# ScalarE's turn re-ordered in a scan kernel: a logarithm, a copy and two more copies moved, and ten loads sent earlier

## The chip, the cores and the metric

The kernel runs on one core of one Trainium2 chip. The metric is the device time of one execution in microseconds. Three runs of the kernel before gave 1794.84 us as their median (1793.52 to 1795.32).

## The reference, cut to what matters

x has 8 x 1024 tokens of 256 numbers. It is normalised to xn, and the output is x + mamba(xn) + ffn(xn).

```
proj = xn @ W_in + b_in;  x_ssm, x_gate = split(proj)
x_conv = silu(causal depthwise conv of 4 taps(x_ssm))
B, C = split(x_conv @ W_bc + b_bc);  dt = softplus(x_conv @ W_dt + b_dt)
h = h * exp(dt * A) + (dt * x_conv) * B        # 16 states for each of 256 channels, along 1024 steps
y = sum over states(h * C) + x_conv * D
mamba = layernorm((y * silu(x_gate)) @ W_out + b_out + xn)
ffn: each token goes to its 2 best of 8 experts; an expert is
     gelu(layernorm(xn @ w1 + b1)) @ w2 + b2, then layernorm(weighted sum + xn)
```

Softplus is computed as max(v, 0) + ln(1 + exp(-|v|)); the logarithm of the change is this one. B and C are split into three bf16 parts (high, middle, lowest) that matmuls then add up.

## The kernel before, in words

There are three stages. The first (to about 304 us) normalises x, projects it, routes the tokens and scatters them sorted by expert to HBM. The second (304 to about 1590 us) is the scan loop with the experts woven into it. The third (from about 1664 us) is the closing stage: it adds x, the mamba rows and the expert rows, with two layer norms. Between the last two lies a tail of seven expert tiles without a scan.

**The loop** runs over 16 chunks of 512 tokens (loop variables b and half, c = 2b + half) and over 8 turns in each (pr, 0 to 7). Turn u = 8c + pr scans two states: scan0_of and scan1_of on VectorE. An even chunk (half 0) begins a sequence and scans its second state in one instruction (line 1418), an odd one in two (line 1422). Beside it turn u carries one expert tile of 128 tokens along a pipeline: up (line 1054), statistics and norm of the hidden layer (lines 1444, 1453), the root by Ln and Exp on ScalarE (lines 703, 705), transposes (1040), Gelu (714), down (1068), the copy of y out of PSUM (copy_y, 693), three turns behind, and GpSimd's scatter-add of y to expert_d (541). Every chunk but the last also prepares the next: convolution in turns 0 and 1, then projections named in TASKS ("bc", "dt0", "dt1", "gate0", "gate1") and the finishing of dt and of the parts of B.

The order on each engine is written out by hand; an engine runs its instructions strictly in that order, and semaphores tie the engines together. What matters here:

- **ScalarE, even turn:** two decays (671, 677), root, a task's copies, the other decay, copy_xT (686), copy_y, then the Gelu table load (722), Gelu of turn u-1, Gelu of turn u, and the load of the table for Exp and Ln (719). **Odd turn:** root, copy_xT, decays, copy_y, a task's copies. At the end of turn 5 came bc_middle (752, 753: B's middle part), soft_exp (783) and soft_ln (787).
- **VectorE, each turn:** scan0, then in some turns one item of the next chunk, scan1 and the rest. In turn 7 the items are bc_lowest (1489, waits for bc_middle) and finish_dt (1494, 1498, waits for soft_ln); in turn 1 it is the gate (1504).
- **TensorE:** in an even turn transpose_h(u) waits for Gelu(u-1), and transpose_x(u+2) waits for copy_y(u-3). Each turn ends with add_up (1089): sixteen transposes of the products that sum into y. scan0 of turn u waits for add_up of turn u-2 (sum_done).
- copy_xT(u+1) waits for the down projection of turn u-3 (y_ready), since both use the bank psX.
- **SP** issues the loads in one queue, turn by turn: B's rows (368), the next expert tile (393, 394), stores of mamba rows (401). After the loop it issued the last five expert tiles, the last mamba store, the gains of the closing stage (446) and then sixteen loads of 256 KB for its first eight slots: x and mamba rows (449). The loads of expert rows follow when all scatters have landed.

The buffers of the closing stage (ex, er0, er1) lie over those of the scan in the tensor area; ex covers what even chunks use and buffers that a chunk prepares early.

Of the kernel before, what the change touches and what calls it, by code (L numbers as in the profile page):

```python
# [23 lines left out]
BATCH, SEQ, DIM, STATE, TAPS = 8, 1024, 256, 16, 4  # L24
EXPERTS, HIDDEN = 8, 512
P = 128
EPS = 1e-5
KD = DIM // P
# [4 lines left out]
RING = 8  # L33
TILES = TOKENS // P
CHUNK = 512
TPC = CHUNK // P
CHUNKS = TOKENS // CHUNK
PAIRS = STATE // 2
SORTED = 2 * TILES + EXPERTS - 1
LAG = 3  # L40
AHEAD = 2
REGION = TILES + 1
FFN_TURNS = SORTED
MAMBA_TURNS = CHUNKS * PAIRS
# [9 lines left out]
BC_TAKEN = TASKS.index("bc") + 1  # L54
CONV_TURN = 1
DT_TAKEN = TASKS.index("dt1") + 1
END_BUFS = 4
END_RING = 8
CONSTS = 17 + 5


# [23 lines left out]
def build_program(nc, x, W_in, b_in, conv_w, conv_b, W_bc, b_bc, W_dt, b_dt, A_log, D_skip, W_out, b_out,  # L85
                  ln_g, ln_b, gate_w, w1, b1, ln1_g, ln1_b, w2, b2, fln_g, fln_b, out):
    x = x.rearrange("b t d -> (b t) d")
# [5 lines left out]
    mamba_d = nc.dram_tensor("mamba_d", [TOKENS, DIM], F32).ap()  # L93
# [7 lines left out]
    with ctx:  # L101
# [97 lines left out]

        ex, er0, er1 = ([end_area.take(2, DIM) for _ in range(END_RING)] for _ in range(3))  # L200
        eo = [end_area.take(2, DIM) for _ in range(END_BUFS)]
# [68 lines left out]
        S = {n: sem(n) for n in names}  # L270
# [34 lines left out]
        def _(sp):  # L305
# [93 lines left out]
            def store_mamba(c):  # L399
                sp.wait_ge(S["mo_copied"], 2 * c)  # L400
                sp.dma_start(mamba_d[(c - 1) * CHUNK:c * CHUNK, :].rearrange("(q p) d -> p q d", p=P),
                             mo_stage[:, :].rearrange("p (q d) -> p q d", d=DIM)).then_inc(S["mo_stored"], 16)

            sp.wait_ge(S["gate_ready"], 2)
            sp.wait_ge(S["zero_fill"], 16 * 2)
            load_ssm(1)
# [5 lines left out]
            for b in range(BATCH):  # L412
                for half in range(2):
                    for pr in range(PAIRS):
                        c = b * 2 + half
                        u = c * PAIRS + pr
                        more = c + 1 < CHUNKS
# [9 lines left out]
                        if pr == 0 and more:  # L427
                            sp.wait_ge(S["gate_ready"], 2 * c + 2)
                            load_chunk(c + 1)
            for t in range(MAMBA_TURNS + 2, FFN_TURNS):  # L430
                load_tile(t, t % RING)
            store_mamba(CHUNKS)


            sp.wait_ge(S["xT_loaded"], 16 * CHUNKS)
            sp.wait_ge(S["xpad_loaded"], 16 * CHUNKS)
            sp.wait_ge(S["gate_ready"], 2 * CHUNKS)
            sp.wait_ge(S["dt_ready"], 2 * CHUNKS)
            sp.wait_ge(S["seed_done"], CHUNKS)
            sp.wait_ge(S["dtx_ready"], CHUNKS)  # L440
            sp.wait_ge(S["y_gated"], CHUNKS)
            sp.wait_ge(S["exp0_done"], KD * MAMBA_TURNS)
            sp.wait_ge(S["exp1_done"], MAMBA_TURNS)
            sp.wait_ge(S["dbx_done"], CHUNKS * STATE + 2)
            for dst, src in end_loads:
                sp.dma_start(dst, src).then_inc(S["w_end"], 16)
            def load_part(k, q, dst, src):
                t0 = (k * END_RING + q) * (2 * P)
                sp.dma_start(dst[q], src[bass.ds(t0, 2 * P), :].rearrange("(n p) d -> p n d", p=P)).then_inc(S[f"ex_in{q}"], 16)

            def load_pair(k, q):

# [8 lines left out]
                             ).then_inc(S[f"e_store{q % END_BUFS}"], 16)  # L461

            ROUNDS = TILES // 2 // END_RING
            sp.wait_ge(S["mo_stored"], 16 * (END_RING * 2 // TPC))
            for q in range(END_RING):
                load_part(0, q, ex, x)
                load_part(0, q, er0, mamba_d)
            sp.wait_ge(S["xin_loaded"], 32 * FFN_TURNS)
            sp.wait_ge(S["y_stored"], 16 * FFN_TURNS)
            for q in range(END_RING):  # L470
# [119 lines left out]
        def _(act):  # L590
# [5 lines left out]

            act.wait_ge(S["pool_consts"], CONSTS)
            def root_of(j):
# [90 lines left out]
            def copy_y(t):  # L689
                act.wait_ge(S["y_ready"], t + 1)  # L690
                if t >= 2:
                    act.wait_ge(S["y_stored"], 16 * (t - 1))
                nc.scalar.activation(y_out[:, t % 2, :], psX[:, DIM:2 * DIM], ACT.Copy, scale=meta[:, t % RING, bass.ds(expert(t), 1)]  # L693
                                     ).then_inc(S["y_copied"], 1)
# [12 lines left out]
            def gelu(u):  # L707

                e = expert(u)
                act.wait_ge(S["hT_done"], u + 1)  # L710
                if u >= 3:
                    act.wait_ge(S["y_ready"], u - 2)
                for k in range(KH):
                    a = nc.scalar.activation(h_Ts[u % 3][:, k, :], hT_bank(u)[:, k * P:(k + 1) * P], ACT.Gelu,  # L714
                                             scale=g1_T[:, bass.ds(e * KH + k, 1)], bias=be1_T[:, bass.ds(e * KH + k, 1)])
                a.then_inc(S["gelu_done"], 1)
# [32 lines left out]
            def bc_middle(g, par):  # L749

                act.wait_ge(S["bc_rest_ready"], g + 1)
                nc.scalar.activation(bc_mid, bc_rest, ACT.Copy)
                nc.scalar.activation(bc_parts[par][BC:2 * BC, :], bc_rest[BC:2 * BC, :], ACT.Copy).then_inc(S["bc_mid_ready"], 1)
# [27 lines left out]
            def soft_exp(g):  # L781
                act.wait_ge(S["soft_taken"], 2 * g + 2)
                nc.scalar.activation(mid, mid, ACT.Exp, scale=-1.0).then_inc(S["soft_exp"], 1)

            def soft_ln(g):
                act.wait_ge(S["soft_exp"], g + 1)
                nc.scalar.activation(mid, mid, ACT.Ln, bias=1.0).then_inc(S["soft_ready"], 1)
# [19 lines left out]
            for b in range(BATCH):  # L807
                for half in range(2):
                    for pr in range(PAIRS):
                        c = b * 2 + half  # L810
                        u = c * PAIRS + pr
                        g, ahead = c + 1, 1 - half
                        state = [(pr * 2 + 2 + k) % STATE for k in range(2)]
                        par = half if pr < PAIRS - 1 else ahead
                        more, ended, go_on = g < CHUNKS, c > 0, u + 1 < MAMBA_TURNS
                        if pr % 2 == 1:
                            hidden_root(u)
                            copy_xT(u + 1)
                            if go_on:
                                decay0_of(u + 1, 0, state[0], g, par)  # L820
                                decay1_of(u + 1, state[1], par)
                                decay0_of(u + 1, 1, state[0], g, par)
                            if u >= LAG:
                                copy_y(u - LAG)
                            if TASKS[pr - 1] is not None and more:
                                take(TASKS[pr - 1], g, ahead)
                        else:
                            decay0_of(u + 1, 0, state[0], g, par)
                            decay1_of(u + 1, state[1], par)
                            hidden_root(u)  # L830
                            if pr == 0:
                                take("gate1", c, half)
                            elif pr == TASKS.index("out0") + 1:
                                if ended:
                                    take_out(c, 0, psT[:, :])
                            elif pr == TASKS.index("out1") + 1:
                                if ended:
                                    take_out(c, 1, psT[:, :])
                            elif more:
                                take(TASKS[pr - 1], g, ahead)  # L840
                            decay0_of(u + 1, 1, state[0], g, par)
                            copy_xT(u + 1)
                            if u >= LAG:
                                copy_y(u - LAG)
                            if pr == 0:
                                if ended:
                                    copy_sum(c)
                        if pr == BC_TAKEN + 2 and more:
                            bc_middle(g, ahead)
                        if pr == DT_TAKEN and more:  # L850
                            soft_exp(g)
                            soft_ln(g)
                        if pr % 2 == 0:
                            with_gelu()
                            if u > 0:
                                gelu(u - 1)
                            gelu(u)
                            with_exp()
                        if pr == PAIRS - 1 and g + 1 < CHUNKS:
                            first_tap(g + 1)  # L860
                        if pr == CONV_TURN:
                            gate_silu_of(c, half)
                            if more:
                                act.wait_ge(S["seed_done"], g)
                                conv_silu(g)
                            with_exp()
            a, b, c, d, e, f, last = range(MAMBA_TURNS, FFN_TURNS)
# [789 lines left out]
```

## Time and profile before

| what | value |
|---|---|
| median of three runs | 1794.84 us |
| the profiled execution | 1793.11 us, its span 1791.3 us |
| busy in the span: TensorE, VectorE, ScalarE, GpSimd | 1526.9, 1512.7, 1287.5, 1002.6 us |
| scan loop, 304 to 1590 us: VectorE, TensorE, ScalarE busy | 1224.6, 1183.5, 1039.7 of 1286.0 us, granted clock 0.99 |
| tail, 1590 to 1664 us: TensorE, ScalarE, VectorE busy | 53.1, 33.7, 11.0 of 74.0 us, granted clock 0.82 |
| closing stage, 1664 to 1791.3 us | DMA share 0.73, 228 GB/s |

Busy shares are means over these stages; what a change is worth is read from the stage, and there from which wait ends last. The table loads, 85 for Gelu's way back (line 719) and 68 for Gelu (line 722), take 1.28 us each. PE is TensorE's matmul row, DVE VectorE, ACT ScalarE, POOL GpSimd, SP the queue of loads and stores.

### The profile page before, as it was taken

The page shows a single profiled execution, that of the slowest core. Times are in us where ns is not written, and L with a number is a line of the kernel's source. Part 1 is how long each engine was busy: PE and PEld are TensorE (multiplying, and loading weights), DVE is VectorE, ACT ScalarE, POOL GpSimd, SP SyncE. Part 2 cuts the span into 40 slices and gives each one's busy share as a digit, 9 for nine tenths or more (in the row PEclk, how much of TensorE's full clock was granted, in tenths as well). Part 3 has the DMA queues.
Part 4 walks back from the last instruction along what each step waited for, and adds up shares of the span by engine and source line. Part 5 has one row for each costly group of instructions (what it writes and reads, how often), then busy time and mean ns, then how long its engine had stood idle before and what let it go on. Part 6 is the DMA issues. An engine that isn't in the chain of part 4 may idle for free.

```text
span 1791.3 us, 27917 instructions
## 1 busy us (share of the span) xinstructions
PE 1526.9 (85%) x6796; PEld 949.7 (53%) x6796; DVE 1512.7 (84%) x2454; ACT 1287.5 (72%) x2425; POOL 1002.6 (56%) x585
## 2 busy tenths in 40 slices
PE   5666656999999898989999999989898999997688
PEld 4453523556556555656556556556565565654232
DVE  6544447999999999999999999999999999951797
ACT  3433336878887787878887877878788878854587
POOL 3645474656656565656666665657566666632233
PEclk9666677999999999999999999999999999998799
DMA  7975483234343343333343433333343333325695
GB/s 239 292 281 194 153 292 119 70 97 112 88 110 84 96 102 104 91 106 89 95 106 93 110 88 96 100 97 92 100 102 96 94 89 89 88 52 133 193 297 169
DMA packets 178468, 228.34 MB, mean 127 GB/s; under 512 B 45967, under 2 KB 145048, under 8 KB 178331
## 3 DMA queue, kind: packets, MB, share of 16 engines
q1 hardware_dynamic: 137422, 166.02, 30.7%
q0 software_dynamic: 25584, 35.54, 10.9%
q10 hardware_dynamic: 15328, 25.20, 3.9%
q8 instruction: 58, 0.95, 0.2%
q14 instruction: 76, 0.62, 0.1%
HBM read 146.17 MB, written 80.53 MB: 127 GB/s over the span
## 4 chain that ended last, share of the span: by engine, by line
DVE 28%; PE 26%; issue 13%; ACT 13%; ACTq 2%; DMA 2%; POOL 1%; DVEq 0%; SPq 0%; POOLq 0%
PE psX L1068 6%; DVE area L1409 6%; PE psY L1089 5%; DVE area L1418 4%; DVE area L1422 4%; PE psH L1054 3%; DVE area L1439 3%; ACT area L677 2%; PE psT L1116 2%; ACT h_T L714 2%; DVE more L1474 2%; DMA expert_d<-y_out,meta 2%; PE psT L1040 2%; PE psT L1146 2%; ACTq L698 2%
## 5 line engine op out<-in xcount | busy, mean ns | idle before, releaser
L557 POOL TENSOR_TENSOR area<-area,more 128x1024 f32<-128x1024 f32 x256 | 600.2, 2363 | 488.5 <-DVE area L1418 250.1
L1439 DVE TENSOR_TENSOR area<-area,psD 128x1024 f32<-128x1024 f32 x256 | 310.2, 1212 | 0.4 <-issue 0.2
L1054 PE MATMUL psH<-w_sb,ffn_xT 128*128 x524 | 255.5, 610 | 43.2 <-DVE area L1453 38.0
L541 POOL DMA_INDIRECT expert_d<-y_out,meta x135 | 220.7, 1635 | 81.0 <-ACT y_out L693 33.0
L1089 PE MATMUL psY<-ident,area 128*128 128x128 f32 x2048 | 252.3, 277 | 0.0
L1089 PEld LDWEIGHTS psY<-ident,area 128*128 128x128 f32 x2048 | 223.7, 142 | 13.7 <-issue 0.4
L677 ACT ACTIVATE area<-area,A_sb 128x512 f32<-128x512 f32 x256 | 170.3, 714 | 80.3 <-DVE area L1422 43.5
L528 POOL DMA_INDIRECT sorted_x<-area,place x128 | 128.2, 1001 | 127.6 <-DVE place L1387 90.8
L1068 PE MATMUL psX<-w_sb,h_T 128*128 x720 | 187.8, 407 | 10.9 <-issue 8.7
L671 ACT ACTIVATE psD<-area,A_sb 128x512 f32<-128x512 f32 x256 | 175.0, 684 | 11.3 <-POOL area L548 4.8
L1054 PEld LDWEIGHTS psH<-w_sb,ffn_xT 128*128 128x128 f32 x524 | 92.4, 192 | 143.4 <-issue 143.2
L1068 PEld LDWEIGHTS psX<-w_sb,h_T 128*128 128x128 f32 x720 | 138.1, 199 | 53.5 <-issue 35.3
L714 ACT ACTIVATE h_T<-psT,be_T,g_T 128x128 f32<-128x128 f32 x352 | 132.6, 457 | 41.3 <-PE psT L1040 40.7
L1409 DVE TENSOR_TENSOR_SCAN area<-psD,h_last,area 128x512 f32<-128x512 f32 x128 | 157.0, 1268 | 4.2 <-PE psY L1089 4.0
L1422 DVE TENSOR_TENSOR_SCAN area<-area,h_last 128x512 f32<-128x512 f32 x128 | 156.3, 1262 | 0.0
L1409 DVE TENSOR_TENSOR_SCAN area<-psD,area 128x512 f32<-128x512 f32 x128 | 149.2, 1208 | 7.3 <-POOL area L557 4.8
L1418 DVE TENSOR_TENSOR_SCAN area<-area 128x1025 f32<-128x1025 f32 x64 | 145.6, 2275 | 0.0
L719 ACT ACT_TABLE_LOAD x85 | 109.1, 1283 | 1.5
L703 ACT ACTIVATE hln<-hmv,eps_col 128x1 f32<-128x1 f32 x135 | 38.9, 288 | 96.5 <-DVE hmv L1447 96.0
L967 PE MATMUL psX<-gate_sb,w_sb 128*128 128x8 f32 x256 | 55.1, 330 | 62.0 <-ACT w_sb L613 59.9
L1444 DVE BATCH_NORM_STATS2 hstats<-psH 128x6 f32<-128x512 f32 x131 | 89.5, 683 | 10.4 <-PE psH L1056 10.2
L1474 DVE SCALAR_TENSOR_TENSOR more<-more,conv_w_sb 128x512 f32<-128x512 f32 x96 | 95.8, 998 | 2.3
(200 smaller groups left out, 2770.0 us busy)
## 6 DMA issues: line engine op xcount, KB each, us to landing
more<-B_rows_d SPq DMA_DIRECT2D x128, 512.0 KB, 4.1
xin<-sorted_x SPq DMA_DIRECT2D x135, 128.0 KB
area<-L_attn_x SPq DMA_DIRECT2D x8, 1024.0 KB
xnT_d<-w_sb ACTq DMA_DIRECT2D x16, 512.0 KB
expert_d<-area ACTq DMA_DIRECT2D x8, 1024.0 KB
ssm_d<-w_sb ACTq DMA_DIRECT2D x16, 512.0 KB
w_sb<-L_ffn_w SPq DMA_DIRECT2D x16, 512.0 KB
more<-ssm_d SPq DMA_DIRECT2D x16, 512.0 KB
```

The lines of the kernel that those rows point to most:

```text
L541: pool.indirect_dma_start(out=expert_d, out_offset=bass.IndirectOffsetOnAxis(ap=meta_tok[:, t % RING, :], axis=0), in_=y_out[:, t % 2, :], ...
L557: pool.tensor_tensor(inflow[:, k], dtx, B_rep[par][:, k].rearrange("p (a t) -> p a t", a=1).to_broadcast([P, KD, CHUNK]), ALU.mult).then_i ...
L671: nc.scalar.activation(decay0[hd], dt_sb[par][:, hd], ACT.Exp, scale=A_sb[:, hd, n:n + 1]).then_inc(S["exp0_done"], 1)
L677: e = nc.scalar.activation(decay[:, 0, hd], dt_sb[par][:, hd], ACT.Exp, scale=A_sb[:, hd, n:n + 1])
L714: a = nc.scalar.activation(h_Ts[u % 3][:, k, :], hT_bank(u)[:, k * P:(k + 1) * P], ACT.Gelu, scale=g1_T[:, bass.ds(e * KH + k, 1)], bias=b ...
L1054: nc.tensor.matmul(h_bank(t), ffn_xT[:, k, :], w1_sb[:, bass.ds(e, 1), k, :].rearrange("p o h -> p (o h)"), start=(k == 0), stop=False)
L1068: nc.tensor.matmul(psX[:, DIM:2 * DIM], h_Ts[t % 3][:, k, :], w2_sb[:, bass.ds(e, 1), k, :].rearrange("p o d -> p (o d)"), start=(k == 0), ...
L1089: m = nc.tensor.matmul(psY[:, q * DIM + hd * P:q * DIM + (hd + 1) * P], h_sb[:, 2 * buf + k, hd, q * P:(q + 1) * P], ident[:, :], is_trans ...
L1409: a = V.tensor_tensor_scan(h_sb[:, buf, hd], decay0[hd], inflow[:, 0, hd], 0.0 if half == 0 else h_last[:, hd, n:n + 1], ALU.mult, ALU.add)
L1418: a = V.tensor_tensor_scan(h_row[:, buf, 0:JOIN], decay_row[:, 0, 0:JOIN], inflow_row[:, 1, 0:JOIN], 0.0, ALU.mult, ALU.add)
L1422: a = V.tensor_tensor_scan(h_sb[:, buf, hd], decay[:, 0, hd], inflow[:, 1, hd], h_last[:, hd, n:n + 1], ALU.mult, ALU.add)
L1439: V.tensor_tensor(h, h, C_rep[k].rearrange("p (a t) -> p a t", a=1) .to_broadcast([P, KD, CHUNK]), ALU.mult).then_inc(S[f"hC{k}_done"], 1)
```

## The change

On ScalarE soft_ln goes from the end of turn 5 into turn 6, ahead of the Gelu table load; copy_y of even turns goes from ahead of that load to between the two Gelus; bc_middle goes from the end of turn 5 to between the two Gelus of turn 6, behind copy_y. On SP the loads of x for all eight slots and of mamba rows for two slots go into turns 3 to 7 of the last chunk, two a turn, behind ten waits; the other six and the gains go ahead of the load of tile 132. VectorE's, TensorE's and GpSimd's orders stay.

```diff
+FIRST_END_TURN = 3
+FREED = 2 * (PAIRS - FIRST_END_TURN) - END_RING
...
+            def load_part(k, q, dst, src):
...
+            def chunk_buffers_free():
+
+                sp.wait_ge(S["xT_loaded"], 16 * CHUNKS)
+                sp.wait_ge(S["gate_ready"], 2 * CHUNKS)
+                sp.wait_ge(S["dt_ready"], 2 * CHUNKS)
+                sp.wait_ge(S["dtx_ready"], CHUNKS)
+                sp.wait_ge(S["seed_done"], CHUNKS)
+                sp.wait_ge(S["y_gated"], CHUNKS - 1)
+                sp.wait_ge(S["exp0_done"], KD * (MAMBA_TURNS - PAIRS))
+                sp.wait_ge(S["exp1_done"], MAMBA_TURNS - PAIRS)
+                sp.wait_ge(S["dbx_done"], (CHUNKS - 1) * STATE + 2)
+                sp.wait_ge(S["mo_stored"], 16 * (END_RING * 2 // TPC))
...
+                        if not more and pr == FIRST_END_TURN:
+                            chunk_buffers_free()
+                        if not more and pr >= FIRST_END_TURN:
+                            for q in range(2 * (pr - FIRST_END_TURN), 2 * (pr - FIRST_END_TURN) + 2):
+                                if q < END_RING:
+                                    load_part(0, q, ex, x)
+                                else:
+                                    load_part(0, q - END_RING, er0, mamba_d)
-            for t in range(MAMBA_TURNS + 2, FFN_TURNS):
+            for t in range(MAMBA_TURNS + 2, MAMBA_TURNS + 4):
                 load_tile(t, t % RING)
-            store_mamba(CHUNKS)
...
             sp.wait_ge(S["y_gated"], CHUNKS)
             sp.wait_ge(S["exp0_done"], KD * MAMBA_TURNS)
             sp.wait_ge(S["exp1_done"], MAMBA_TURNS)
             sp.wait_ge(S["dbx_done"], CHUNKS * STATE + 2)
+            for q in range(FREED, END_RING):
+                load_part(0, q, er0, mamba_d)
             for dst, src in end_loads:
                 sp.dma_start(dst, src).then_inc(S["w_end"], 16)
...
+            for t in range(MAMBA_TURNS + 4, FFN_TURNS):
+                load_tile(t, t % RING)
+            store_mamba(CHUNKS)
...
-            sp.wait_ge(S["mo_stored"], 16 * (END_RING * 2 // TPC))
-            for q in range(END_RING):
-                load_part(0, q, ex, x)
-                load_part(0, q, er0, mamba_d)
...
                             copy_xT(u + 1)
-                            if u >= LAG:
-                                copy_y(u - LAG)
                             if pr == 0:
                                 if ended:
                                     copy_sum(c)
-                        if pr == BC_TAKEN + 2 and more:
-                            bc_middle(g, ahead)
                         if pr == DT_TAKEN and more:
                             soft_exp(g)
+                        if pr == DT_TAKEN + 1 and more:
                             soft_ln(g)
                         if pr % 2 == 0:
                             with_gelu()
                             if u > 0:
                                 gelu(u - 1)
+                            if u >= LAG:
+                                copy_y(u - LAG)
+                            if pr == BC_TAKEN + 3 and more:
+                                bc_middle(g, ahead)
                             gelu(u)
                             with_exp()
```

BC_TAKEN is 3 and DT_TAKEN is 5, so bc_middle stood in turn 5 and now stands in turn 6.

## Rows read from the trace of the kernel before

**Rows 1.** Busy time by stretch, sixteen turns of the loop; engines in the order PE, PEld, DVE, ACT, POOL
```profile
1023.04:1187.94 164.90, 150.84 (x737) 96.26 (x738) 157.57 (x185) 134.00 (x252) 101.38 (x49) 1.00 0.38 97
```
**Rows 2.** Timeline of VectorE, odd chunk, turns 3 to 7: start, duration, instruction, [idle before]
```profile
1057.03 0.81 DVE L1453 TENSOR_SCALAR area<-psH,hmv,hrs 128x512 f32<-128x512 f32 x1 [0.51 <-ACT hrs L705]
...
1075.64 0.81 DVE L1453 TENSOR_SCALAR area<-psH,hmv,hrs 128x512 f32<-128x512 f32 x1 [0.90 <-ACT hrs L705]
...
1079.87 2.44 DVE L1422 TENSOR_TENSOR_SCAN area<-area,h_last 128x512 f32<-128x512 f32 x2
...
1085.46 0.81 DVE L1453 TENSOR_SCALAR h_norm<-psH,hmv,hrs 128x512 f32<-128x512 f32 x1 [1.23 <-ACT hrs L705]
...
1087.59 2.46 DVE L1409 TENSOR_TENSOR_SCAN area<-psD,h_last,area 128x512 f32<-128x512 f32 x2 [0.18 <-PE psY L1089]
1090.07 0.68 DVE L1489 TENSOR_TENSOR more<-more 32x512 bf16<-32x512 f32 x1
```
**Rows 3.** Timeline of VectorE, the even chunk that follows, turns 5 to 7
```profile
1157.52 0.81 DVE L1453 TENSOR_SCALAR area<-psH,hmv,hrs 128x512 f32<-128x512 f32 x1 [0.55 <-ACT hrs L705]
...
1167.34 0.81 DVE L1453 TENSOR_SCALAR h_norm<-psH,hmv,hrs 128x512 f32<-128x512 f32 x1 [1.21 <-ACT hrs L705]
...
1171.97 0.68 DVE L1489 TENSOR_TENSOR more<-more 32x512 bf16<-32x512 f32 x1
```
**Rows 4.** Timeline of ScalarE, the odd chunk, turns 4 to 6
```profile
1068.03 0.48 ACT L693 ACTIVATE y_out<-psX,meta 128x256 f32<-128x256 f32 x1
1068.53 1.28 ACT L722 ACT_TABLE_LOAD   x1
...
1072.26 1.51 ACT L714 ACTIVATE h_T<-psT,be_T,g_T 128x128 f32<-128x128 f32 x4 [0.92 <-PE psT L1040]
...
1079.73 0.63 ACT L752 ACTIVATE more<-more 96x512 bf16<-96x512 f32 x1
...
1082.11 1.06 ACT L787 ACTIVATE more<-more 128x1024 f32<-128x1024 f32 x1
...
1083.69 1.32 ACT L677 ACTIVATE area<-area,A_sb 128x512 f32<-128x512 f32 x2
...
1086.42 0.37 ACT L686 ACTIVATE ffn_xT<-psX 128x256 f32<-128x256 f32 x1
...
1088.48 1.51 ACT L714 ACTIVATE area<-psT,be_T,g_T 128x128 f32<-128x128 f32 x4
```
**Rows 5.** Timeline of TensorE: odd chunk turns 4, 5 and 7, even chunk turn 5
```profile
1071.48 0.63 PE L1040 MATMUL psT<-ident,h_norm 128*128 128x128 f32 x4 [0.58 <-ACT h_T L714]
...
1085.58 1.97 PE L1089 MATMUL psY<-ident,area 128*128 128x128 f32 x16
...
1098.55 1.98 PE L1054 MATMUL psH<-w_sb,ffn_xT 128*128 x4 [1.61 <-DVE area L1453]
...
1167.60 1.97 PE L1089 MATMUL psY<-ident,area 128*128 128x128 f32 x16
```
**Rows 6.** Busy time by stretch (PEclk third from the end); chain that ended last, two chunks apart
```profile
961.80:965.20 3.40, 3.40 (x8) 2.26 (x8) 3.25 (x7) 2.21 (x5) 2.09 (x1) 0.50 0.49 158
...
857.44 1.91 PE psY L1089 x16
1023.04 1.91 PE psY L1089 x16
```
**Rows 7.** Tail: the chain that ended last, and timelines of TensorE and ScalarE
```profile
1632.67 7.83 DMA expert_d<-y_out,meta
...
1641.26 6.80 DMA expert_d<-y_out,meta
...
1657.90 3.75 DMA expert_d<-y_out,meta
...
1609.58 0.38 PE L1029 MATMUL psX<-ident,xin 128*128 128x128 f32 x2
...
1655.41 0.47 ACT L693 ACTIVATE y_out<-psX,meta 128x256 f32<-128x256 f32 x1 [4.93 <-PE psX L1070]
```

More of the change, by code:

```diff
@@ L402, in store_mamba @@
                              mo_stage[:, :].rearrange("p (q d) -> p q d", d=DIM)).then_inc(S["mo_stored"], 16)
+            def load_part(k, q, dst, src):
+                t0 = (k * END_RING + q) * (2 * P)
+                sp.dma_start(dst[q], src[bass.ds(t0, 2 * P), :].rearrange("(n p) d -> p n d", p=P)).then_inc(S[f"ex_in{q}"], 16)
+            def chunk_buffers_free():
[9 more added lines that the diff above has]
+                sp.wait_ge(S["mo_stored"], 16 * (END_RING * 2 // TPC))
             sp.wait_ge(S["gate_ready"], 2)
@@ L429, in _ @@
                             load_chunk(c + 1)
-            for t in range(MAMBA_TURNS + 2, FFN_TURNS):
-                load_tile(t, t % RING)
-            store_mamba(CHUNKS)
[L435 to L440, printed above, removed]
+                        if not more and pr == FIRST_END_TURN:
[7 more added lines that the diff above has]
+            for t in range(MAMBA_TURNS + 2, MAMBA_TURNS + 4):
+                load_tile(t, t % RING)
             sp.wait_ge(S["y_gated"], CHUNKS)
@@ L444, in _ @@
             sp.wait_ge(S["dbx_done"], CHUNKS * STATE + 2)
+            for q in range(FREED, END_RING):
+                load_part(0, q, er0, mamba_d)
             for dst, src in end_loads:
                 sp.dma_start(dst, src).then_inc(S["w_end"], 16)
-            def load_part(k, q, dst, src):
-                t0 = (k * END_RING + q) * (2 * P)
-                sp.dma_start(dst[q], src[bass.ds(t0, 2 * P), :].rearrange("(n p) d -> p n d", p=P)).then_inc(S[f"ex_in{q}"], 16)
+            for t in range(MAMBA_TURNS + 4, FFN_TURNS):
+                load_tile(t, t % RING)
+            store_mamba(CHUNKS)
             def load_pair(k, q):
```

## The prediction

> **What bounds the kernel now.** I read first the busy time by stretch. Over sixteen turns in the middle of the scan VectorE works 157.6 of 164.9 us, TensorE 150.8, ScalarE 134.0 [rows 1]: VectorE is the bound, TensorE close behind. Then I took VectorE's timeline for the waits that repeat in every chunk, and ScalarE's and TensorE's timelines over the same turns for what ends them. In an odd chunk VectorE waits 0.51 us in turn 3, 0.90 in turn 5 and 1.23 in turn 6 for the hidden layer's root (line 705), and 0.18 in turn 7 for TensorE's transposes into the y sum (line 1089) [rows 2]; in an even one 0.55 and 1.21 for the root [rows 3], and some 0.3 for TensorE. Some 2.4 us of 82 are all that better order can win in a chunk. In the tail the chain that ended last runs through TensorE, then through the scatters of y, two of them at 7.83 and 6.80 us and the last at 3.75 [rows 7].
>
> Clock times below are the trace's, for the odd chunk of rows 2, 4 and 5. An instruction of ScalarE counts from its start to the start of the next, since they overlap.
>
> **Part 1, y copy between the Gelus.** Before the change the copy stands ahead of the Gelu table load in every even turn: it starts at 1068.03 and the table load follows at 1068.53 [rows 4]; without it the load follows copy_xT, at about 1068.17. Behind it nothing is lost: ScalarE sits idle 0.92 us between the two Gelus for TensorE's transposes [rows 4], and the copy takes 0.48. TensorE's transpose_x now waits for a copy that ends 0.5 us after the first Gelu, while the transposes ahead of it take 0.44: nothing, at most 0.1 on TensorE. The chain to the next root and, through the first Gelu, TensorE's turn (its transposes at 1071.48 wait for that Gelu [rows 5]) start 0.36 us earlier. So turn 3's 0.51 falls to 0.15 and turn 5's 0.90 to 0.54: 0.72 an odd chunk, 0.36 an even one. GpSimd's scatter comes a turn later and has room.
>
> **Part 2, what leaves turn 5.** B's two copies and the logarithm, 1079.73 to 1083.07 (0.62 ahead of the decays at 1083.69) less the exponential's 1.09, are 2.25 us that stood before the decays and root of turn 6 [rows 4]. The root is then limited by its own decay, which waits for VectorE's second scan, and turn 6's wait of 1.23 goes. What is late next is TensorE: from 1071.48 to the end of its sum at 1087.55 (1085.58 + 1.97) no row has an idle time in front of it [rows 5]. It moves by the 0.36 of part 1 and no more, so VectorE's first scan of turn 7 starts at 1087.23 in place of 1087.59 [rows 2]. The 1.23 is given back there, as a wait of about 1.4 for TensorE. Part 2 by itself is worth 0.
>
> **Part 3, where the logarithm and B's copies go.** Behind VectorE's first scan of turn 7 stands B's lowest part (line 1489, at 1090.07 [rows 2]), which waits for these copies, and behind it in VectorE's order stand dt's two products, the second scan, the hidden statistics: everything. Now they run in turn 6 behind the first Gelu. VectorE's second scan of turn 6 ends at 1082.31 - 0.36 = 1081.95; decay, root, output copy and decay take 2.73 to copy_xT (1083.69 to 1086.42 [rows 4]), 1084.72. copy_xT waits for y_ready, the down projection that ends as TensorE's sum starts, 1085.58 + 0.07 - 0.36 = 1085.29 [rows 5]: 1085.35. Then copy_xT 0.26, logarithm 1.08, table load 1.30: first Gelu at 1087.99 (1088.48 before [rows 4]). Gelu 1.51, y copy 0.36, B's copies 0.64 and 0.64: done at 1091.14, and line 1489 starts at 1091.18. VectorE would be there at 1087.23 + 2.48 = 1089.71: a new wait of 1.47 us. Against 1090.07 it is 1.11 later, part 1's 0.36 of turn 4 included. In the even chunk TensorE's sum starts at 1167.60 [rows 5], so copy_xT goes at 1167.37, and the same 5.82 behind it line 1489 starts at 1173.19 against 1171.97 [rows 3]: 1.22 later. The logarithm itself, done by 1086.7, is in time for the products that follow. The second Gelu starts some 0.3 us later than before and has time: no root is wanted before 1096.
>
> Nothing repays this: turns 7, 0 and 1 hold dt's products and the convolution, VectorE runs through them without a wait worth the name, and ScalarE and TensorE start them when VectorE lets them. So an odd chunk becomes 1.11 - 0.36 = 0.75 longer, an even one 1.22. Seven odd and eight even chunks prepare another: 5.3 + 9.8 = 15.0. Bounds: were copy_xT not held by TensorE, 0.62 and 1.07 less, so 0.13 and 0.15 a chunk, +2; were the 0.36 of part 1 not won, 1.47 and 1.58, +23. I take +15, since y_ready's place is read from rows.
>
> A rule of the Trainium skill bears on the table load. The row has 1.28 us, to 1069.81; the first Gelu ends 0.92 ahead of 1072.26 and takes 1.51, so it starts at 1069.83, 0.02 behind [rows 4]. The Trainium skill, "ScalarE: Activation LUTs", section "What ACT_TABLE_LOAD costs", states 1283 ns for the load and about 1380 ns of drain for every switch. The load agrees; of the drain these rows show nothing, and the measurement decides; by the page B's copies would be ready 1.4 us later in every chunk, an estimate of 21 us more.
>
> **Part 4, TensorE's clock.** In turn 7 TensorE waits 1.61 us for the norm, at 1098.55 [rows 5]; it will run dry 0.36 earlier and go on 1.11 later, 3.1 us. In the loop the granted clock fell to the lower level (0.50, 1.2 GHz) for 3.4 us here and there, as at 961.8 in a turn 1, where TensorE waits for VectorE's scan. The two chunks that hold two such falls took 165.60 us (857.44 to 1023.04 [rows 6]), the next two, without one, 164.90 [rows 1]: 0.35 a fall. I take one in every second of fifteen chunks, +2.6. Bounds: 0, and, as TensorE loses 1.7 us in 3.4 at half speed, 15 x 1.4 = +21 if all but 0.3 of that came onto the path in every chunk.
>
> **Part 5, the closing stage's loads.** Ten of the sixteen x and y loads (256 KB each) go to turns 3 to 7 of the last chunk, two a turn behind SP's own; the six others and the gains go ahead of load_tile(132). SP's ten added waits are on things long done by turn 3, and the next wait, for VectorE's gate, ends near 1596. From there 1.8 MB at the closing stage's 228 GB/s are 8 us, and load_tile(132) queues behind them: it lands near 1605 and is wanted by TensorE at 1609.58 [rows 7]. That is hidden. GpSimd's scatter beside them may take the 7.8 of the slow one [rows 7]; the next is wanted a turn later. Without those loads beside them the scatters at 1632.67 and 1641.26 should cost 3.8 like the last [rows 7]. That is 7.1 us, but the last scatter then waits for the last y copy (1655.41 + 0.47 + 0.42 = 1656.30, 1657.90 before [rows 7]), which TensorE's last down projections hold: -1.6. Bounds 0 and, were the y copies earlier too, -7. The last chunk has no B and no dt and wins about 0.3 by part 1.
>
> **Sum.** 1793.1 (profiled execution; span 1791.3 and 1.8 around it) + 15.0 + 2.6 - 1.6 - 0.3 = 1808.8. The median of the runs shown (1794.8) is 1.7 above the profiled one: 1810.5, said as 1810.
>
> **Rivals.** (a) Faster: ScalarE reaches B's copies in time. Place: line 1489 in turn 7; it decides if the copies end before 1089.7, 1.5 us ahead of my count. Then each chunk keeps part 1, 7 x 0.72 + 8 x 0.36 = 7.9, with 1.9 from the end: 1785 in the runs' terms. For it: VectorE's waits on the root do go; against it: Gelu, y copy and B's copies alone are 3.15 us behind a Gelu that has not started before 1088 in any count of mine. Chance 0.12.
> (b) All waits of VectorE in turns 3 to 7 vanish, TensorE's too: 15 x 1.4 more, 1764. Against it: TensorE's unbroken 16 us. Chance 0.04. The Trainium skill, "Perfetto Trace Analysis", section "Optimization Strategy", tells to find the gaps of the engine one optimizes for and to make what they wait for start sooner; by that rule (b) is the outcome, and the rows agree on the gaps but show a second dependency behind each.
> (c) The change does little, because copy_xT is not held: the lower bounds hold (+2 - 1.9, no clock cost), 1795. Chance 0.12.
> (d) The clock falls in every chunk behind the longer wait and lies on the path: +21 in place of 2.6, 1829. Chance 0.08.
> My forecast, 0.64; its own range, with part 3 and part 4 between their nearer bounds, 1800 to 1820.
>
> **Numbers.** About 0.2% (3.6 us) is what a measurement of this kernel can tell from no change. Faster by more: (a) and (b), 0.16. Within: most of (c), 0.11. Slower: the forecast, (d) and a little of (c), 0.73. The range leaves out (a), (b) and the far end of (d), and of (c) it keeps its upper half: 1796 to 1825.
>
> **What would show it.** Right: in the changed kernel line 1489 has a wait of about 1.5 us on line 753 in turn 7 of each of fifteen chunks; the root's wait in turn 6 is gone, turn 5's about halved; line 1409 of turn 7 waits some 1.4 for line 1089; two chunks take about 167 us, not 165; TensorE's wait at turn 7 is near 3 us; scatters in the tail are all near 3.8. Wrong: no wait at line 1489, or a chunk pair at or under 165 us.

## The result, and the profile after

The changed kernel takes 1818.88 us (median of 6 runs, 1817.07 to 1823.16), the kernel before 1795.08 beside it (6 runs, 1793.02 to 1798.43): a ratio of 1.0132 with a 95% interval of 1.0116 to 1.0149, slower by some 24 us. The profiled execution has a span of 1815.3 us, 24.0 above that of before. The lines of the code moved down by 16 or 17: 1453, 1409, 1489, 1504, 1089 of before are now 1470, 1426, 1506, 1521, 1106.

The 24.0 fall into three stretches. VectorE's first scan starts 3.4 us later (271.65 to 275.09), ahead of anything that was changed; in the profiles of e1 to e8, which have the same code ahead of it, it starts anywhere between 271.66 and 284.19, so these 3.4 are not taken for the change's. From there to the first hidden statistics behind the loop it takes 1339.63 us in place of 1315.48: +24.2. The rest takes 3.6 less. What happened in the loop is read from the view of waits, VectorE's, over the loop: what waited, for what, sum in us, how often, the longest. Before:

```profile
DVE h_norm L1453 <- ACT hrs L705: 18.7, 15, 1.5
DVE area L1453 <- ACT hrs L705: 11.6, 19, 0.9
DVE area L1409 <- PE psY L1089: 6.5, 19, 0.7
DVE more L1504 <- PE psY L1110: 5.3, 8, 2.9
```

The same view, changed kernel:

```profile
DVE area L1426 <- PE psY L1106: 27.6, 22, 2.0
DVE more L1506 <- ACT more L769: 24.0, 15, 2.3
DVE more L1521 <- PE psY L1127: 15.3, 14, 3.3
DVE area L1470 <- ACT hrs L721: 2.9, 9, 0.5
```

The waits on the root, which the change aims at, did go: 30.3 us became 2.9. In their place stand TensorE's sum (6.5 to 27.6), B's lowest part waiting for its copies (none to 24.0, once in each of 15 chunks) and, which the prediction had no row for, the gate of turn 1 (5.3 to 15.3). The net is +27.7; VectorE's busy time is 2.5 us less between the first gate and the fifteenth (below), so the loop grows by a little less.

VectorE's timeline shows where they stand, in the odd chunk that answers to [rows 2] and in the even one of [rows 3]:

```profile
1092.44 0.81 DVE L1470 TENSOR_SCALAR area<-psH,hmv,hrs 128x512 f32<-128x512 f32 x1 [0.45 <-ACT hrs L721]
...
1104.79 2.46 DVE L1426 TENSOR_TENSOR_SCAN area<-psD,h_last,area 128x512 f32<-128x512 f32 x2 [1.91 <-PE psY L1106]
1108.73 0.68 DVE L1506 TENSOR_TENSOR more<-more 32x512 bf16<-32x512 f32 x1 [1.49 <-ACT more L769]
...
1188.83 2.34 DVE L1426 TENSOR_TENSOR_SCAN area<-psD,area 128x512 f32<-128x512 f32 x2 [1.67 <-PE psY L1106]
1192.78 0.68 DVE L1506 TENSOR_TENSOR more<-more 32x512 bf16<-32x512 f32 x1 [1.61 <-ACT more L769]
```

Turn 5 keeps 0.45 of its 0.90 on the root, turn 6's 1.23 is gone, and turn 7 has two waits, one behind the other. ScalarE's timeline of the same turn 6 tells why the second is there:

```profile
1102.97 0.38 ACT L702 ACTIVATE ffn_xT<-psX 128x256 f32<-128x256 f32 x1 [1.01 <-PE psX L1087]
1103.25 1.05 ACT L803 ACTIVATE more<-more 128x1024 f32<-128x1024 f32 x1
1104.32 1.28 ACT L738 ACT_TABLE_LOAD   x1
1105.62 1.50 ACT L730 ACTIVATE area<-psT,be_T,g_T 128x128 f32<-128x128 f32 x4
1107.00 0.49 ACT L709 ACTIVATE y_out<-psX,meta 128x256 f32<-128x256 f32 x1
1107.36 0.63 ACT L768 ACTIVATE more<-more 96x512 bf16<-96x512 f32 x1
1108.00 0.63 ACT L769 ACTIVATE more<-more 32x512 bf16<-32x512 f32 x1
```

copy_xT (line 702) waits 1.01 us for TensorE's down projection; logarithm, table load, Gelu, y copy and the two copies of B follow it without a gap, and 5.8 us after its start line 1506 can start. The Gelu starts 0.02 us behind the end of the table load. The Trainium skill, "ScalarE: Activation LUTs", section "What ACT_TABLE_LOAD costs", adds about 1380 ns of drain to a switch; the trace does not agree, here as little as in [rows 4].

The third wait is TensorE's. Its timeline in the odd chunk, turn 7 and turn 1:

```profile
1117.20 2.67 PE L1071 MATMUL psH<-w_sb,ffn_xT 128*128 x4 [2.83 <-DVE area L1470]
...
1132.10 1.04 PE L1127 MATMUL psY<-ident,mo_stage 128*128 128x128 f32 x8
```

Beside it the busy time by stretch (PEclk, the granted clock, is the third column from the end): ahead of turn 7's up, behind its start, and from the first gate to the fifteenth.

```profile
1114.30:1117.10 2.80, 0.07 (x1) 0.00 (x0) 2.76 (x7) 1.92 (x6) 2.55 (x2) 1.00 0.00 0
1118.40:1121.70 3.30, 3.30 (x8) 1.12 (x7) 3.30 (x3) 2.91 (x5) 2.40 (x2) 0.50 0.45 128
...
375.50:1553.79 1178.29, 1072.38 (x5153) 680.23 (x5152) 1098.12 (x1286) 939.50 (x1749) 709.14 (x336) 0.98 0.37 95
```

The last stretch of the kernel before, between the same two gates:

```profile
370.72:1525.71 1154.99, 1063.10 (x5153) 679.69 (x5152) 1100.58 (x1286) 937.61 (x1749) 709.62 (x336) 0.99 0.38 97
```

TensorE stands idle for 2.83 us, then the granted clock is at the lower level (0.50, 1.2 GHz) for some 3.4 us and the up takes 2.67 in place of the 1.98 of [rows 5]. The chunk's gate in turn 1 waits 1.41 us for line 1127. The trace's record of the granted clock has twelve such falls in the loop, six before. Ten of the twelve begin within 1.3 us behind the start of turn 7's up, and the gate that follows each of those ten waits 1.0 us or more (13.9 in all); in the five other chunks it waits 0.35 at most. An idle time of 2.8 to 3.0 us stands ahead of turn 7's up in all those chunks but the first (2.60), with a fall or without.

In the tail the chain that ended last now ends with three scatters of one length, where [rows 7] had two slow ones:

```profile
1672.80 3.75 DMA expert_d<-y_out,meta
1677.30 3.70 DMA expert_d<-y_out,meta
1681.75 3.85 DMA expert_d<-y_out,meta
```

### The profile page after: what moved, and what is told of

It is laid out like the page before. It is cut to its first block, busy times and chain, and to the rows that moved or that the text cites. A ratio compares the mean times of both kernels' runs of the same rounds, so it can differ in the third digit from the quotient of the medians.

```text
span 1815.3 us, 27919 instructions
## 1 busy us (share of the span) xinstructions
PE 1533.7 (84%) x6796; PEld 949.3 (52%) x6796; DVE 1509.7 (83%) x2454; ACT 1289.0 (71%) x2425; POOL 1001.7 (55%) x585
## 4 chain that ended last, share of the span: by engine, by line
PE 37%; DVE 23%; issue 12%; ACT 9%; ACTq 3%; DMA 1%; POOL 0%; DVEq 0%; SPq 0%; POOLq 0%
PE psX L1085 8%; PE psH L1071 6%; PE psY L1106 6%; PE psT L1133 5%; DVE area L1439 3%; DVE area L1426 3%; DVE area L1435 3%; PE psT L1057 2%; DVE more L1491 2%; ACT L738 2%; DVE area L1456 2%; ACTq L714 2%; PE psT L1163 2%; ACT h_T L730 2%; DVE area L1470 1%
## 5 line engine op out<-in xcount | busy, mean ns | idle before, releaser
L1071 PE MATMUL psH<-w_sb,ffn_xT 128*128 x524 | 266.7, 633 | 61.6 <-DVE area L1470 57.3
L1085 PE MATMUL psX<-w_sb,h_T 128*128 x720 | 181.5, 396 | 15.9 <-issue 13.5
L1426 DVE TENSOR_TENSOR_SCAN area<-psD,h_last,area 128x512 f32<-128x512 f32 x128 | 157.0, 1268 | 15.2 <-PE psY L1106 15.2
L1085 PEld LDWEIGHTS psX<-w_sb,h_T 128*128 128x128 f32 x720 | 134.4, 194 | 58.3 <-issue 41.7
```

The costliest lines, as they stand in the source:

```text
L1071: nc.tensor.matmul(h_bank(t), ffn_xT[:, k, :], w1_sb[:, bass.ds(e, 1), k, :].rearrange("p o h -> p (o h)"), start=(k == 0), stop=False)
L1085: nc.tensor.matmul(psX[:, DIM:2 * DIM], h_Ts[t % 3][:, k, :], w2_sb[:, bass.ds(e, 1), k, :].rearrange("p o d -> p (o d)"), start=(k == 0), ...
L1426: a = V.tensor_tensor_scan(h_sb[:, buf, hd], decay0[hd], inflow[:, 0, hd], 0.0 if half == 0 else h_last[:, hd, n:n + 1], ALU.mult, ALU.add)
```

## The experiments

"Loop" is the time between the first gate and the fifteenth, 14 chunks, in the profiled execution: 1154.99 us before, 1178.29 in the changed kernel. Ratios are to the kernel before on the same chip, with their 95% intervals; its median there was 1793.88 us for e1 to e4, 1799.70 for e5 to e8 and 1792.21 for e9 and e10. These three groups ran on three chips; loops of different groups are compared as they are.

**e1 and e2, the two halves.** e1 is the kernel before with SP's part alone (the diff's lines on loads and waits), e2 with ScalarE's part alone (the diff's last hunk).

> SP's part of the change alone on the kernel before. My theory (the tail of the changed kernel was 3.6 us shorter than before, 73.8 for 77.4, and the scan's loss is all ScalarE's): 1.6 to 3.6 us faster than before, scan loop within 0.5 us of before, the two scatters of 7.8 and 6.8 us near 3.8. Rival (the ten early loads disturb the last chunk): no gain, with the last chunk more than 1 us longer.

> ScalarE's part alone, SP as before. My theory: all of the scan's 27.5 us and none of the tail's gain, so 25 to 29 us slower than before (ratio 1.014 to 1.016), with line 1489's wait near 1.5 us in fifteen chunks. Rival (SP's loads have a share in the loss): under 20 us slower.

e1: 1791.95 us, 0.9990 (0.9977 to 1.0004). The runs can't tell it from no change. Its loop is 1153.80, 1.2 under that of before, where the expectation allowed 0.5 either way. In its profile the tail, from the end of the loop to the closing stage's first work, is 73.25 us (77.37 before, 73.77 in the changed kernel), and its last three scatters take 3.87, 3.76 and 3.87. e2: 1820.70 us, 1.0152 (1.0118 to 1.0185); loop 1181.68; line 1490 (the 1506 of the change) waits 24.0, the sum 29.6, the gate 16.4; the tail stays at 76.2 with two scatters of 7.05 and 6.61. So the loss is ScalarE's alone. The tail's gain goes with the loads in the profiles: the tail takes 72.7 to 74.4 us in the eight profiled kernels that have them early and 75.7 to 77.4 in the four that don't. By the runs alone it is not shown.

**e3, B's copies back in turn 5**, the rest of the change kept.

```diff
+                        if pr == BC_TAKEN + 2 and more:
+                            bc_middle(g, ahead)
...
-                            if pr == BC_TAKEN + 3 and more:
-                                bc_middle(g, ahead)
```

> The changed kernel with B's middle copies back at the end of turn 5 (logarithm in turn 6, y copy between the Gelus and the loads as changed). My theory: the wait of B's lowest part goes, TensorE's sum stays the limit at turn 7 (1.4 to 1.9 us a chunk), TensorE's idle time at turn 7 is back near 1.6 us and with it the clock's falls there, so each chunk keeps the 0.4 to 0.7 us of the y copy: 7 to 13 us faster than before, ratio 0.993 to 0.996. Rival 1 (the logarithm's or the y copy's place costs the time): 5 us or more slower than before. Rival 2 (every wait gone): 25 us faster.

1785.41 us, 0.9953 (0.9934 to 0.9972): faster than both kernels. Loop 1147.04; no wait at line 1506; the sum's wait is 21.9, the gate's 5.3. B's two copies cost 31 us of the loop where the change put them. In the waits that is the 24.0 of line 1506, the gate's 10.0 and 5.7 on the sum, less 3.4 that goes back to the root: 36 in all, some 3 of them in the first chunk, which the loop's time leaves out. No fall of the clock lies in e3's loop, where the kernel before has six.

**e4, VectorE's order turned.** The change with dt's products ahead of B's lowest part in turn 7, so that the copies hold up nothing.

```diff
-                        if pr == BC_TAKEN + 4 and more:
-                            bc_lowest(g, ahead)
...
+                        if pr == BC_TAKEN + 4 and more:
+                            bc_lowest(g, ahead)
```

> The changed kernel with one edit on VectorE: in turn 7 dt's two products go ahead of B's lowest part, so that the copies have 2.5 us more. No other order changes. My theory: copies that are ready 1.5 us after VectorE asked are in time, the wait of B's lowest part goes, and the result is that of the run with the copies back in turn 5: 7 to 13 us faster than before. Rival (ScalarE's and TensorE's order, not VectorE's place in the queue, sets the end of the chunk): 10 us or more slower than before still.

1782.26 us, 0.9938 (0.9915 to 0.9960), with nothing of ScalarE's order touched. Waits of VectorE over the loop of e4:

```profile
DVE area L1426 <- PE psY L1106: 27.5, 21, 2.0
DVE more L1521 <- PE psY L1127: 5.4, 8, 2.9
DVE area L1470 <- ACT hrs L721: 2.7, 10, 0.5
```

The wait at line 1506 is gone, and the gate's is back at what it was before the change; the sum's stays to a tenth (27.6 in the changed kernel). Between its gates the granted clock is 1.00 (no fall in the loop):

```profile
369.91:1517.40 1147.49, 1057.06 (x5153) 674.52 (x5152) 1097.55 (x1285) 940.44 (x1749) 709.58 (x336) 1.00 0.39 97
```

**e5, more work for TensorE.** The changed kernel with the first half of the gate's projection computed twice in turn 6.

```diff
+                    if name == "gate0" and g > 0:
+                        for k in range(KD):
+                            nc.tensor.matmul(psT[:, :], W_in_sb[:, k, DIM:DIM + P], xT_in[:, k], start=(k == 0), stop=(k == KD - 1))
```

> The changed kernel, in which TensorE computes the first half of the gate's projection twice in turn 6 of every chunk (the same numbers land in the same bank, nothing else moves). That is about 1.7 us more of TensorE's work a chunk, put into the 2.8 us that it stands idle ahead of turn 7's up. Theory, the granted clock falls because of that wait, and the half-speed stretch is what holds the gate at line 1524: the wait ahead of turn 7's up is near 1.1 us, the falls at turn 7 are gone, the gate's waits shrink from 15.3 us to about 5.5, the wait at line 1509 stays near 24, and the whole is 8 to 10 us faster than the changed kernel, near 1809, although TensorE works some 26 us more. Rival, the gate waits because of the order of the work alone: no gain, 1819, or up to 26 us slower if TensorE's work lies on the path.

1811.62 us, 1.0072 (1.0051 to 1.0092): TensorE is busy for 13 us more in the loop (1085.14 against 1072.38) and the kernel is 0.6% faster than the changed one (1.0072 over 1.0132). The 26 that were expected left out that seven falls fewer between the gates give back about 1.7 us of TensorE's time each (an estimate from 3.4 us at half speed). Waits of VectorE over the loop of e5, and TensorE's turn 7 in the odd chunk:

```profile
DVE area L1429 <- PE psY L1106: 27.6, 23, 2.0
DVE more L1509 <- ACT more L769: 24.0, 15, 2.3
DVE more L1524 <- PE psY L1127: 5.2, 8, 2.9
...
1115.78 1.98 PE L1071 MATMUL psH<-w_sb,ffn_xT 128*128 x4 [1.14 <-DVE area L1473]
```

Of the large waits only the gate's moved, from 15.3 to 5.2, what it was before the change. The idle time ahead of turn 7's up is 1.14 us, the up takes 1.98 again, and no fall of the clock begins there in any chunk. The loop is 1170.16, so that 15.2 of the 23.3 are what the waits cost without the clock, and 8.1 the clock.

**e6, the y copy alone** between the Gelus, on the kernel before.

```diff
-                            if u >= LAG:
-                                copy_y(u - LAG)
...
+                            if u >= LAG:
+                                copy_y(u - LAG)
                             gelu(u)
```

> The kernel before with one part alone: the copy of y between the two Gelus in even turns; logarithm, B's copies and SP's loads as before. Theory, part 1 of the prediction: the waits on the root in turns 3 and 5 shrink by 0.36 us each, an odd chunk wins 0.72 and an even one 0.36, 5 to 8 us, near 1787, as far as TensorE lets it; no wait at B's lowest part. Rival, TensorE's sum is late by the same amount and takes the gain: 0 to 2 us, 1793. Second rival, transposes of x that wait for the later copy hold TensorE: slower than 1795.

1791.83 us, 0.9965 (0.9950 to 0.9980): 4 to 9 us faster by the runs, 2.9 by the loop of the profile. Its waits over the loop:

```profile
DVE h_norm L1453 <- ACT hrs L705: 20.3, 15, 1.6
DVE area L1409 <- PE psY L1089: 10.2, 23, 1.9
...
DVE area L1453 <- ACT hrs L705: 3.8, 10, 0.5
```

The waits on the root in turns 3 and 5 fell by 7.8, the 7.9 that the prediction's first rival counts; 1.6 of it came back at turn 6's root and 3.7 at the sum. By the runs the theory holds (5 to 8 us); by the profile most of the gain went to other waits, as its first rival says, and the loop gains less than the theory's least. No profile of the kernel before was taken beside e6's, and which of the two measures is nearer stays open.

**e7 and e8, the logarithm back in turn 5**, in the changed kernel and in e4.

```diff
                             soft_exp(g)
-                        if pr == DT_TAKEN + 1 and more:
                             soft_ln(g)
```

> The changed kernel with the logarithm alone put back at the end of turn 5; B's copies and the y copy stay between the Gelus. Theory: B's copies are what is late at line 1506, and the Gelu ahead of them is held by copy_xT and the table load, so taking 1.08 us of logarithm from turn 6 brings B's copies forward by at most 1.1 us while turn 6's root comes 1.08 later: line 1505 still waits some 0.4 to 1.5 us a chunk (6 to 24 in all), and the time is 1800 to 1820. Rival, the logarithm's place ahead of the table load is the cost: the wait at line 1505 is gone and the time near 1785.

> The kernel of e4 (dt's products ahead of B's lowest part on VectorE), with the logarithm back at the end of turn 5. It asks what the logarithm's new place is worth once B's copies hold nobody. Theory, VectorE's roots of turn 6 come later by up to 1.08 us a chunk, but TensorE's sum of turn 5 ends at the same time anyhow, so the wait only goes back from the sum to the root: 0 to 4 us slower than e4, 1782 to 1787. Rival, the logarithm's place is what wins: 10 us and more slower than e4, 1793 and up.

e7: 1818.01 us, 1.0089 (1.0059 to 1.0119); line 1505 still waits 19.4, and the loop, 1174.31, is 4.0 under that of the changed kernel. So the logarithm's place has a share in the loss, 4.6 of line 1506's 24.0 and 4.5 of the sum's 27.6, of which the root takes 3.0 back, while most of it stays with B's copies, as e3 shows. e8: 1788.52 us, 0.9931 (0.9909 to 0.9954), not to be told from e4's 0.9938. By the runs the logarithm's new place is worth nothing that can be told from noise. The loops say otherwise: e8's, 1152.19, is 4.7 above e4's, but it comes from another chip, and seven falls of the clock lie in it where e4's has none. Something between 0 and 5 us stays open.

**e9 and e10, a shorter stretch of TensorE**: half of dt's projection left out, in e4 and in the kernel before, so that both compute incomplete values of dt. The helper `project` loops over as many weights as it is given.

```diff
-                    project(psT[:, :], [W_dt_sb[:, k, hd * P:(hd + 1) * P] for k in range(KD)], x_conv, "dt_ready")
+                    project(psT[:, :], [W_dt_sb[:, k, hd * P:(hd + 1) * P] for k in range(1)], x_conv, "dt_ready")
```

> The kernel of e4 with half of dt's projection left out (one of its two matmul passes over the channels, in turns 4 and 5, so dt's values are incomplete). Only one of the two projections lies in TensorE's unbroken stretch ahead of the sum that turn 7 waits for; it goes from 1.72 us to 0.86. Theory, that stretch is what holds VectorE in turn 7 once the roots come earlier: the waits for the sum (27.5 us in e4) fall by some 0.86 in each of 15 chunks, to about 15, and the time by 8 to 13 us against e4, near 1771 where before is 1794 (ratio to before near 0.987). Rival, another dependency stands right behind the sum (the root again, or the down projection): the wait only changes its name and the gain is under 3 us.

> The kernel before with the same half of dt's projection left out. Theory, there the root of turn 6 is late by 1.2 us and TensorE's sum ends just with it, so shorter matmuls win little: the waits on the root stay near 30 us, those on the sum (6.5 us) may go, 0 to 5 us in all, near 1791. Rival, TensorE's stretch was the bound of the kernel before as well: 8 to 13 us faster, near 1784.

e9: 1772.36 us, 0.9906 (0.9877 to 0.9936), loop 1138.24, 9.3 under e4's. e10: 1787.81 us, 0.9981 (0.9961 to 1.0001), loop 1150.45, 4.5 under that of before. Waits of VectorE over the loop, first of e9:

```profile
DVE area L1426 <- PE psY L1106: 15.9, 19, 1.2
DVE area L1470 <- ACT hrs L721: 5.5, 16, 0.5
```

and of e10:

```profile
DVE h_norm L1453 <- ACT hrs L705: 18.4, 15, 1.5
DVE area L1453 <- ACT hrs L705: 12.4, 22, 0.9
```

With the roots early (e9) the matmuls taken out come off the path: the sum's wait falls from 27.5 to 15.9. With the roots late (e10) the waits on the root keep their 30 us, and what little is won is what the sum had (6.5 before, 1.3 in e10). This is the second dependency behind each gap of the kernel before, seen by itself. By the runs alone the intervals of e4 and e9 overlap; the waits and the loop carry this reading.

## Why the prediction came out as it did

In the profiled executions the prediction's sum is +15.7 (1808.8 against 1793.1) and the measured difference 24.0. Term by term:

| term | predicted | measured |
|---|---|---|
| parts 1 to 3 and the last chunk, in the loop | +14.7 | +14.2 (the loop's 24.2 less the gate's 10.0) |
| part 4, the clock | +2.6 | +10.0 |
| part 5, the tail | -1.6 | -3.6 |
| ahead of the loop, not the change's | 0 | +3.4 |

The first line agrees better than its parts do: single waits inside it are off by up to 0.5 us a chunk, and some of the agreement is luck.

**Part 1**, the y copy, gives turns 3 and 5 what was said (e6: 7.8 us off those two waits), turn 5 keeping 0.45 against 0.54 foretold. Whether the later turns pass it on whole is not settled: in e6's profile 5.3 of the 7.8 came back as other waits, and the loop is 2.9 shorter, while the runs say 4 to 9.

**Part 2**, worth 0: the root's wait of turn 6 went and the sum took its place, 1.91 and 1.67 against "about 1.4". e9 and e10 show that it is TensorE's stretch of work that holds the sum, and that it did so just behind the root before.

**Part 3**, the new wait: 1.49 in the odd chunk and 1.61 in the even one, against 1.47 and 1.58. copy_xT was held, as worked out, though by 1.01 in place of 0.62 in the odd chunk and by 0.97 in place of 1.07 in the even one. The two chunks from the gate at 1048.27 to that at 1216.42, with one fall of the clock in them, took 168.15 us, about 167 being foretold. e4 takes this wait away; the clock's falls go with it, and what is left of the change is faster than the kernel before. e4 is also rival (a) made true by other means: its 1782.26 stands beside the 1785 worked out for it.

**Part 4** is the term that was mis-sized. TensorE's wait at turn 7 was foretold at 3.1 and is 2.83; a fall in every second chunk became ten at that place in fifteen. The price was the error: 0.35 a fall was read from falls in turns 1 of before, while a fall at turn 7 delays the matmuls that the gate of turn 1 waits for, 1.0 us a time in the mean (10.0 over ten). By e5's loop the clock cost 8.1, also three times the 2.6. "Runs through them without a wait worth the name", said of turns 7, 0 and 1, failed at that gate. e5 shows it: fill the idle time, and of the large waits the gate's alone goes. Rival (d), a fall in every chunk at 1.4, had the mechanism and place nearer, and was too dear at +21.

**Part 5**: the scatters became short, as foretold. But the last one did not wait for the last y copy: that copy stands at 1679.30 us, 1.6 us early enough, since the last down projection ran in 1.99 us and not at the half speed of before (3.77), and the chain of scatters sets the end. Why the clock was higher there was not tried.

The root's gaps were real and were closed, and the time rose. The Trainium skill, "Perfetto Trace Analysis", section "Optimization Strategy", tells to make what the gaps wait for start sooner; e3 and e4 are what came of that rule here: 8.5 and 11.6 us under the kernel before, some 4 of it from the tail, out of the 30 that the gaps hold.

## What to carry to other kernels

Before work is moved on an engine that is off the path, look who waits for that work in the place that it is moved to, and what is queued behind the waiter: here two copies of 0.63 us held one small instruction of VectorE and with it everything behind. If the move is wanted, turn the waiter's order as well (e4: two items changed places, and 1.3% slower became 0.6% faster). And a new idle time on TensorE can cost twice, as here: once as a wait, and once for what runs at the lower clock behind it.

## What the runs showed of the hardware

In the changed kernel the granted clock fell in ten of fifteen chunks right behind an idle time of TensorE of 2.6 to 3.0 us, and not in the other five behind the same (2.79 to 3.02). In e2 and e7, with idle times of 2.8 to 3.0 us there, it fell in eleven and in eight chunks of fifteen, and again the gates behind a fall waited 1.0 us or more and the others 0.35 at most, but for the loop's last gate, which waits 2.93 without a fall, in e7 as in the kernel before. Behind 0.9 to 1.3 us, with other work put in front (e5), it did not fall there at all; nor did it in the kernel before, where TensorE does the same work up to there without any added and stands idle for 1.36 to 1.79 us. So the shorter idle time is enough without the added work.

The ten falls cost 10.0 us together, 0.9 to 1.2 us each but for the last (0.36). So 1.7 us of matmuls computed twice in every chunk made the kernel 0.6% faster. Two of the twelve falls came elsewhere, and no gate waited for them.
